# Ternary weight rounding on GpSimd one step ahead, two input transposes on TensorE, sums shared evenly

## The edit

- `task_pool` becomes a multiply by 1/w_scale and an add of 192 into bf16, whose integers there are one apart, so that the write rounds to the nearest. It reads `stg` for the last time, and it is what sets `tk["task", n]`. It is queued one step ahead of the task's DVE work (save for the first of each matrix, 32 and 96). The two `tern` buffers go by the piece number i and not by n.
- `task_run` of a q task becomes two DVE operations: clamp `tern` in place to 191..193, then add -192 and write fp8.
- Sums of W2 are shared: even pieces on DVE, odd ones on ACT (all were on ACT).
- The tiles 0 and 1 are transposed by PE (`x_pe`: eight transposes into PSUM, one ACT copy).
- Order: pieces 12 to 23 are issued without a DMA transpose ahead of them, x2 and x3 come later, the wout casts stand behind steps 0 and 1, the first stg loads start in step 2 and the tasks in step 4 (before: step 1).
- `front_pool` multiplies by 1.0 and adds the mean in one operation with two scalars.
- `ones` moves into the region of the staging places and is written in step 3.

```diff
-    tern = [sb("tern%d" % i, D, U8) for i in range(2)]
+    tern = [sb("tern%d" % i, D, BF16) for i in range(2)]
...
-        for i in range(16):
+        for i in range(8):
             piece_load(i)
-            if i == 1:
+            if i == 3:
                 load_x(1)
-            if i == 3:
-                dma("sp", masks, masks_d, d_const, [tk["cb"]])
-                tk["cm"] = (d_const, d_const.n)
-            if i == 7:
-                load_x(2)
-            if i == 11:
-                load_x(3)
...
+        def x_pe(t):
+            b = tbank()
+            for c in range(DC):
+                tk["X", t] = tr(tb[b][:, c * 128:(c + 1) * 128],
+                                xln[:, c * 128:(c + 1) * 128], identb,
+                                [tok("xln", t), tfree[b], tok("cb")]
+                                if c == 0 else (), sig=(c == DC - 1))
+            tk["xlnT", t] = tfree[b] = act(xlnT[t % 2], tb[b], AF.Copy,
+                                           [tok("X", t)])
...
-            ts("dve", wsc[:, o + 1:o + 2], wsc[:, o:o + 1], 0.5, None,
-               ALU.mult, waits=[a])
-            ts("dve", wsc[:, o + 2:o + 3], wsc[:, o:o + 1], -0.5, None,
-               ALU.mult, waits=[a])
+            tk["rws", g] = recip(wsc[:, o + 1:o + 2], wsc[:, o:o + 1], [a])
...
-            tk["tern", n] = ts("pool", tern[n % 2], stg[slot(n)],
-                               wsc[:, 5 * g + 2:5 * g + 3], None, ALU.is_lt,
-                               waits=[task_ld[n], tok("thr", g),
-                                      tok("ternq", n % 2)])
+            tk["task", n] = ts("pool", tern[i % 2], stg[slot(n)],
+                               wsc[:, 5 * g + 1:5 * g + 2], RNW, ALU.mult,
+                               ALU.add, [task_ld[n], tok("rws", g),
+                                         tok("ternq", i % 2)])
...
-                if n < 32 and n % 2 == 0:
+                if i % 2 == 0:
                     v = red(a, s, ALU.add, [task_ld[n]], absv=True)
...
-                v = op("dve", lambda e, th=wsc[:, 5 * g + 1:5 * g + 2]:
-                       e.scalar_tensor_tensor(
-                           out=dst, in0=s, scalar=th, in1=tern[n % 2],
-                           op0=ALU.is_gt, op1=ALU.subtract, saturate=False),
-                       [tok("tern", n), tok("w", 3, "a"), tok("w", 3, "v")]
-                       + [tok("task", k) for k in range(90, 96) if g == 1])
-                tk["ternq", n % 2] = v
-                tk["task", n] = v
+                w = tern[i % 2]
+                v = ts("dve", w, w, RNW + 1.0, RNW - 1.0, ALU.min, ALU.max,
+                       [tok("task", n)])
+                v = op("dve", lambda e: e.tensor_scalar(
+                    out=dst, in0=w, scalar1=-RNW, scalar2=None, op0=ALU.add,
+                    saturate=False),
+                    [v, tok("w", 3, "a"), tok("w", 3, "v")]
+                    + [tok("task", k) for k in range(90, 96) if g == 1])
+                tk["ternq", i % 2] = v
...
-            tk["xc", t] = ts("pool", xcb[t % 2], x1r[t % 4], nmean[:, t:t + 1],
-                             None, ALU.add,
+            tk["xc", t] = ts("pool", xcb[t % 2], x1r[t % 4], 1.0,
+                             nmean[:, t:t + 1], ALU.mult, ALU.add,
...
-        x_tr(0)
+        x_pe(0)
+        for i in range(8, 12):
+            piece_load(i)
+        dma("sp", masks, masks_d, d_const, [tk["cb"]])
...
-        x_tr(1)
-        for i in range(16, 24):
+        x_pe(1)
+        for i in range(12, 24):
             piece_load(i)
+            if i == 15:
+                load_x(2)
+        load_x(3)
...
-        for i in range(24, npc):
-            piece_cast(i)
...
-        for j in range(1, nstep):
+        for j in range(4, nstep):
...
-        for n in range(6):
-            task_load(to_load.pop(0))
...
-            while to_load and (prior[to_load[0]] is None or
+            while j >= 2 and to_load and (prior[to_load[0]] is None or
...
-                if tasks[n][0][0] == "q":
+                if n in (32, 96):
+                    task_pool(n)
+            for n in at_step[j + 1] if nxt else ():
+                if tasks[n][0][0] == "q" and n not in (32, 96):
                     task_pool(n)
...
+            if j < 2:
+                for i in range(24 + 4 * j, 28 + 4 * j):
+                    piece_cast(i)
```

More of the change, by code:

```diff
@@ L12 @@
 F8 = mybir.dt.float8e4
-U8 = mybir.dt.uint8
 AF = mybir.ActivationFunctionType
@@ L27 @@
 RND = 1536.0
+RNW = 192.0
 BIG = 3.0e38
@@ L113, in _build @@
             for i in range(2, 6)]
-    tern = [sb("tern%d" % i, D, U8) for i in range(2)]
+    tern = [sb("tern%d" % i, D, BF16) for i in range(2)]
     junk = sb("junk", D, BF16)
-    ones = sb("ones", 128, F32, at=cur[0])
-    cur[0] += 512
+    ones = sb("ones", 128, F32, at=W0 + 32 * 1024)
     assert cur[0] <= _SB_TOP, cur[0]
@@ L251, in vcopy, with memset @@
             return op("dve", lambda e: e.tensor_copy(out=out, in_=in_), waits)
-        def memset(q, ap_, val):
-            return op(q, lambda e: e.memset(ap_, val))
+        def memset(q, ap_, val, waits=()):
+            return op(q, lambda e: e.memset(ap_, val), waits)
         tk = {}
@@ L273, in _build @@
         tk["konst"] = k1
-        tk["ones"] = memset("pool", ones, 1.0)
         def load_x(t):
@@ L820, in _build @@
         xln_(0)
-        x_tr(0)
+        x_pe(0)
+        for i in range(8, 12):
+            piece_load(i)
+        dma("sp", masks, masks_d, d_const, [tk["cb"]])
+        tk["cm"] = (d_const, d_const.n)
         for i in range(8):
@@ L905, in _build @@
             late = t == nt - 1
-            while to_load and (prior[to_load[0]] is None or
+            if j == 3:
+                tk["ones"] = memset("pool", ones, 1.0,
+                                    [tok("w", 3, "a"), tok("w", 3, "v")])
+            while j >= 2 and to_load and (prior[to_load[0]] is None or
                                tok("task", prior[to_load[0]]) is not None):
```

## The computation

```python
x = x + attn(layernorm(x), w_qkv, w_out)   # 16 heads of 64, causal, window of 128 keys
x = x + ffn(layernorm(x), W1, b1, W2, b2)

def bitlinear(x, W, b):
    w_scale = clip(mean(abs(W)), EPS, None)
    Wq = clip(round(W / w_scale), -1.0, 1.0) * w_scale
    x_scale = clip(max(abs(x), axis=-1), EPS, None)
    xq = clip(round(x * (127 / x_scale)), -128, 127) * (x_scale / 127)
    return xq @ Wq.T + b

def ffn(x, W1, b1, W2, b2):
    return bitlinear(gelu(bitlinear(x, W1, b1)), W2, b2)   # 1024 -> 4096 -> 1024
```

## The kernel as it stood

| | before |
|---|---|
| median of 3 runs | 1699.8 us (1697.65 to 1706.72) |
| profiled execution | 1694.8 us |
| its span, slowest core | 1693.2 us (1678.7 to 1693.2 over the cores) |
| PE busy | 1522.3 us (90%) |
| DVE busy | 1063.2 us (63%) |
| ACT busy | 801.1 us (47%) |
| POOL busy | 408.5 us (24%) |
| DMA, mean | 127 GB/s |

### Its profile

One profiled execution on the slowest core, in us unless ns is written; L12 is line 12 of the kernel. 1 busy time (PEld: TensorE's weight loads), 2 busy tenths in 40 slices (PEclk: granted clock), 3 DMA queues, 4 the chain that ended last, 5 costly groups with the idle time before them and its releaser, 6 DMA issues.

```text
span 1693.2 us, 33711 instructions; the slowest of 8 cores (1678.7 to 1693.2 us)
## 1 busy us (share of the span) xinstructions
PE 1522.3 (90%) x11716; PEld 839.0 (50%) x11716; DVE 1063.2 (63%) x2626; ACT 801.1 (47%) x1856; POOL 408.5 (24%) x199
## 2 busy tenths in 40 slices
PE   0589889989888878898799999999999999999998
PEld 0466666656565545663344444444444444444443
DVE  2378777776676776766666666666666656566652
ACT  2477766767665555663443333333333333333421
POOL 0000233333444565310221212121121212121200
PEclk9799999999999999998899999999999999999998
DMA  8877766665645455425334243424253434334332
GB/s 261 263 192 220 234 169 189 190 184 183 188 126 163 121 167 151 113 72 136 72 84 95 74 106 63 106 63 106 63 110 67 105 72 97 81 88 95 74 81 51
DMA packets 279192, 214.78 MB, mean 127 GB/s; under 512 B 241392, under 2 KB 241520, under 8 KB 279024
## 3 DMA queue, kind: packets, MB, share of 16 engines
q1 hardware_dynamic: 274416, 195.83, 45.2%
q0 software_dynamic: 4608, 16.78, 2.9%
HBM read 120.29 MB, written 33.55 MB: 91 GB/s over the span
## 4 chain that ended last, share of the span: by engine, by line
PE 63%; DVE 10%; DMA 9%; issue 6%; POOL 5%; ACT 4%; SPq 2%; DVEq 0%; POOLq 0%; ACTq 0%
PE av L202 27%; PE f L202 22%; PE sc L202 13%; POOL tern L223 4%; DVE msc L452 2%; DMA stg<-w2t 2%; DMA x1sp<-xr 2%; ACT junk L218 2%; DVE PT L251 1%; SPq L188 1%; DMA xr<-xc 1%; DMA wst<-wout 1%; DVE lnc L333 1%; DMA wst<-wqkv 1%; DVE W1q L665 1%
## 5 line engine op out<-in xcount | busy, mean ns | idle before, releaser
L202 PE MATMUL av<-W2q,hqT 128*128 128x512 fp8e4 x2048 | 450.0, 381 | 3.4 <-DMA hqT<-hq 3.4
L218 ACT ACTIVATE hbuf<-hb 128x512 f32<-128x512 f32 x256 | 160.8, 629 | 460.8 <-DVE hb L235 460.7
L218 ACT ACTIVATE probs<-msc,cells 128x256 bf16<-128x256 f32 (+1 forms) x512 | 250.8, 491 | 186.9 <-DVE cells L452 178.2
L202 PEld LDWEIGHTS av<-W2q,hqT 128*128 128x128 bf16 x2048 | 201.2, 98 | 247.1 <-issue 7.5
L202 PE MATMUL f<-xlnT,wqkv_sb 128*128 128x128 bf16 x4096 | 256.2, 222 | 64.6 <-ACT wqkv_sb L218 39.7
L202 PEld LDWEIGHTS f<-xlnT,wqkv_sb 128*128 128x128 bf16 x4096 | 237.1, 99 | 81.1 <-issue 80.7
L223 POOL TENSOR_SCALAR stg<-xr,nmean 128x1024 f32<-128x1024 f32 x32 | 90.9, 2842 | 644.5 <-DMA xr<-x1sp 621.3
L202 PE MATMUL f<-W1q,xlnT 128*128 128x512 fp8e4 x1040 | 237.4, 381 | 4.6 <-DVE hb L235 3.3
L202 PE MATMUL sc<-W1q,xlnT 128*128 128x512 fp8e4 x1008 | 229.7, 382 | 10.2 <-DVE hb L235 10.2
L223 POOL TENSOR_SCALAR tern<-stg,wsc 128x1024 uint8<-128x1024 f32 x64 | 186.2, 2910 | 99.1 <-DVE W1q L665 50.3
L452 DVE CUSTOM_DVE_ANT_0 msc<-sc,masks 128x256 f32<-128x256 f32 (+1 forms) x512 | 182.1, 413 | 28.6 <-PE sc L202 24.1
(11 more groups left out here) (73 smaller groups left out, 1332.1 us busy)
## 6 DMA issues: line engine op xcount, KB each, us to landing
stg<-w1t SPq DMA_DIRECT2D x64, 512.0 KB, 5.8
stg<-w2t SPq DMA_DIRECT2D x64, 512.0 KB, 4.7
xr<-xc SPq DMA_DIRECT2D x32, 512.0 KB, 5.2
x1sp<-xr POOLq DMA_DIRECT2D x32, 512.0 KB, 3.5
xr<-x1sp SPq DMA_DIRECT2D x32, 512.0 KB, 4.4
y<-msc SPq DMA_DIRECT2D x32, 512.0 KB, 3.3
wst<-wqkv SPq DMA_DIRECT2D x24, 512.0 KB, 12.7
wst<-wout SPq DMA_DIRECT2D x8, 512.0 KB, 17.2
```

What stands on the lines that cost most here:

```text
L202: return op("pe", lambda e: e.matmul(out=out, lhsT=lhsT, rhs=rhs, start=start, stop=stop), waits, sig)
L218: return op("act", lambda e: e.activation(out=out, in_=in_, func=func, **kw), waits)
```

## Forecast, written ahead of the run

Before the feed-forward part, DVE waiting for POOL's tern while weights are quantized makes PE late; the prologue's loads also cost time. 15 + 65 + 1.6 = 81.6 us off 1694.8 gives 1613, median 1618, range 1597 to 1652.

## Measured

Faster: a run takes 4.5% less time than it did.

The changed kernel takes 1626.9 us (median of 4 runs, 1623.96 to 1689.89; the run of 1689.89, in which one die had a lower granted clock, is left out of the comparison, as such runs are of every kernel below). Ratio to the kernel before: 0.9554, 95% interval 0.9518 to 0.959, so 4.5% faster. The forecast was 1618, range 1597 to 1652. The profiled execution took 1624.0 us with a span of 1622.4; before it was 1693.2. A trace has all eight cores of its run; lines are from the slowest core, unless a mean over the eight is named.

The account below looks back on a forecast made before the run.

Parts of the forecast that it names:

- Prologue, 15: Start of the kernel: transposes off SP and reordered loads bring PE's early steps forward by 15 us, bounds 10 and 20.
- 4.5 + 1.5: Prologue, steps 0 to 3: 4.5 us for PE's wait on tile 2's transpose, 1.5 for moving the wout casts.
- Tiles, 65: Attention tiles 1 to 29: 631.5 us before, 566.5 after, 65 us less; 81 or 45 with other rates.
- the slower rival: Weight tiles: DVE and POOL shut each other out, 154 us on DVE, 1772 us; decides from 1.3 us per pair; 3%.
- the forecast W2 rate: Tiles where W2 is quantized: 19.6 us a tile after the change, 24.9 before.
- Prices: Weight rounding: DVE's clamp and rebase together 1.15 us (bounds 0.86 and 1.76), POOL's multiply and add 1.2 us.
- at one element a cycle: Rival on DVE's rebase, the fp8 write: it takes 1.33 us, 36 us more in all, about 1654; 13%.
- Place and release: Weight tiles: POOL's op one step ahead and freeing stg itself; both tern waits taken as gone.
- Loads still late: Rival: half of the 37.4 us that tern waited for loads stays with DVE, 18 us more, 1636; 10%.
- Sums split evenly: W1 stretch: sixteen W2 sums move from ACT to DVE, 19.5 us of DVE work, about 1.4 a tile.
- front_pool, 1.6: After the attention part: POOL's centring op at 1.2 us, not 2.83, ends the stretch 1.6 us sooner, once.

Follow-up runs that it names:

- e1: The changed kernel with POOL's op for the next step queued behind DVE's pair at column step c=1 only; median 1610.4 us, ratio 0.9471 to the kernel before.
- e9: The changed kernel with stg given back by DVE's pair instead of POOL's op; profiled 1649.8 us, ratio 0.9709 to the kernel before.
- e3: The kernel before with the new prologue edits alone (tasks from step 4); profiled 1688.1 us, ratio 0.9949 to the kernel before.
- e5: The changed kernel with POOL's next op waiting for DVE's last pair at every column step; profiled 1612.4 us, ratio 0.9513 to the kernel before.
- e7: The changed kernel with the sums of W2 all on ACT again; profiled 1616.6 us, ratio 0.9531 to the kernel before.
- e10: The changed kernel with POOL's next op behind DVE's pair at c=1 and W2's sums on ACT; profiled 1601.5 us, ratio 0.9439 to the kernel before.

## Review

### Why the prediction was right, and where it missed

By its own steps, in the span of the slowest core: 70.8 us came off where 81.6 were forecast. Two misses partly cancel in this.

- **Prologue, 15:** 20.3 on the slowest core (step 4 from 92.75 to 72.49), 5.3 more than forecast and just over its upper bound of 20. V began 9.8 us sooner (9.2 forecast) and the transfers have no gap, so that part is right; from V to step 4 it took 21.0 us where it took 31.4, 10.5 less where 4.5 + 1.5 were put. Which of the two terms was too small was not parted. The mean over the eight cores, 15.5, meets the forecast by luck: the sum was made from one core's rows.
- **Tiles, 65:** from step 4 on, what is left of 70.8 after 20.3 and the 1.4 below is 49.1, 16 short (52 by the means, 13 short). By xln, tile 1 to 29, it is 631.5 - 583.8 = 47.7. The pieces: tiles 1 to 8 took 155.1 for the forecast 145.7, W1 244.7 for 242.4, W2 164.6 for 156.8 + 2. What made the first of these longer, in tiles where mostly sums run, was not taken apart (by the means they took 149.8). DVE waited 8.6 us there for loads of x, where it had waited 4.0.
- **The step that failed** in the weight tiles is the one against the slower rival: "POOL's next op can start only when DVE has freed the tern buffer, so it runs right behind a pair". There are two buffers, and at c=1 POOL is held by xln and the spill, so that its op meets the pair. I had read exactly that hold-up in the kernel before (tern behind xln and spill at 591.94) and did not ask where the op would fall once it led by a step. e1 removes this meeting and gets the forecast W2 rate, 19.63 for 19.6; by the means W1 and W2 together fall by 12.7 us.
- **The clock** had no term and no rival. It rose to 0.99 and 1.00 in the stretches of the weight tasks; how much of the tiles' gain it carried is open.
- **The slower rival** (DVE and POOL shut each other out) was thus real, at 20/64 = 0.3 us per pair; it would have decided from 1.3. The Trainium skill's rule ("SBUF — State Buffer", Who interferes with whom), that a DVE op in a two-port mode and a GpSimd op exclude each other for the whole instruction, agrees with this trace: 1.86 where the op alone takes 0.69, ending 0.54 after POOL's.
- **Prices.** The pair's 1.15 and POOL's 1.2 were right, and the rebase is not at one element a cycle (median 0.694, rival gone). The Trainium skill ("DVE: opcode table, instruction layouts, handler registers and perf-mode slots", Perf-mode slots) allows a one-source op with an fp8 stream two elements a cycle; 0.694, about half of the old op's 1.333, agrees.
- **Place and release.** The prediction credited both without parting them. Alone, each undone costs 2.3% and 1.6%; the W2 part needs both.
- **Loads still late** did not happen (tern waits 0.6), but e9 shows on what that hung.
- **Sums split evenly.** Costed as 19.5 us of DVE work, and it is a cost: W1 tiles are 0.6 us each shorter without it, too little to be told in the kernel's time.
- **front_pool, 1.6:** 1.07 in the four hq ops. From tile 29 to the end the span shrank by 1.4.

The forecast was 8.9 us low by the median: 10.8 from the terms above (15.9 too much in the tiles and 0.2 at the end, 5.3 too little in the prologue), less 2.1, since the median lies 2.9 over the profiled execution and not 5.0; the rest is rounding.

### What to carry to other kernels

When an op is moved ahead in one engine's queue, look up what its engine is doing at every step of the loop, and name the other engine's ops that it will then run beside; a mean price per pair hides the one step in four where they meet. When a producer is moved ahead, ask also who gives the buffer back: with two buffers the lead is lost if the consumer still frees them. A mark in the middle of a run is not yet a gain: the prologue alone moved step 4 by 20.2 us and the end by 8.7, since work put behind the mark still has to be done. And before a difference of a few microseconds between two runs is explained, the same stretch is read on all cores of both: four such differences here (W2 in e3, e5, e7 and e10) were the choice of core.

### What the runs showed of the hardware

- On POOL, over 128x1024 f32, the one-scalar form (compare or add) took 2.84 us and the multiply-and-add form 1.11 to 1.13, whether it wrote bf16 (tern) or f32 (stg of front_pool). In front_pool both forms compute the same x + nmean.
- A DVE op with one source that meets a POOL op took 1.86 in place of 0.694 (rebase) or 1.56 in place of 0.42 (clamp), while POOL's op beside it stayed at 1.12 to 1.13: in these rows DVE alone paid. In others POOL did: 1.63 for its op at 508.34 of the changed kernel, begun 0.04 after a rebase that took 0.69.
